# Nine builds of packed activation tiles moved ahead of the three small joined pairs, and the middle pair mirrored in PSUM

## The chip, the cores and the metric

One core of a Trainium2 chip runs the whole kernel. The metric is device microseconds (us) of one execution; the kernel before has a median of 871.08 us over three runs (870.98 to 871.84). TensorE is PE, VectorE is DVE, ScalarE is ACT, GpSimd is POOL; SyncE, SP, issues DMAs.

## What is computed

From x (512 rows, 64 columns) the reference forms all columns, all products of two different columns and all products of three: 64 + 2,016 + 41,664 features. It multiplies them by W (43,744 x 512), adds a bias, normalizes each row (layer norm) and applies ReLU.

```python
pw = x[:, pairs[:, 0]] * x[:, pairs[:, 1]]
tp = x[:, trips[:, 0]] * x[:, trips[:, 1]] * x[:, trips[:, 2]]
feats = jnp.concatenate([x, pw, tp], axis=1)
h = feats @ W + b
...
return jax.nn.relu(hn)
```

## The kernel before

**The work.** The triples that begin with column i are x_i times a run of pair products. So the kernel multiplies tiles of 128 pair products (the stationary operand, four column blocks of 128 batch rows) with tiles of 128 rows of W (512 columns), sums them in PSUM, and multiplies the sum by x_i when it drains the bank into `acc` in SBUF. Such a set with one i is a *group*. Every operand is split into a high and a low part (`a_hi`, `a_lo`, `w_hi`, `w_lo`), and each product is three matmuls (lines 1022 to 1024): high x high, high x low, low x high.

**Units.** All of PE's work after its start is a list of 328 *units*, in one order that every engine follows. A unit is one tile of W or two; each is split once on ACT (line 835, the cast to `w_hi`) and once on DVE (line 909, `w_lo`), into a ring of eight slots. In the part that matters here a unit is 12 matmuls. The first groups run alone; then come thirteen large *joined pairs* (pairs 0 to 12, up to unit 267), and from unit 268 on the tail that this change touches. A joined pair takes two groups together as a 2 x 2 block product with seven products in place of eight: P1, P5, P2, P6, P3, P7, P4, here in the order of issue. They need sums of W tiles (T1 to T4, DVE, line 926). In some pairs one group has a further tile, unit "tile" (E), ahead of P4.

**Banks.** PSUM has eight banks, and a unit writes two (a product) or four (a tile), by `BANK` (line 120): P1, P6, P7 in 0 and 1; P5, P3 in 2 and 3; P2 and the extra tile's first half in 4 and 5; P4 and its second half in 6 and 7. Before P6 can start PE waits until P1's banks are drained, before P7 until P6's are, before P3 until P5's are. A drain is one DVE instruction for each bank, line 936. Drains of a small pair stand in DVE's order two units after their unit, those of a stretch of packed tiles three units.

**The tail.** The features that fill no whole tile are *packed* into 36 tiles with ragged rows. Their products were formed earlier and stored in DRAM (`q_list`). Units 268 to 327 are four *stretches* of nine packed tiles with three *small pairs* between them (pairs 13, 14, 15, each of seven products and one extra tile):

- stretch 0: units 268 to 276; pair 13: 277 to 284
- stretch 1: units 285 to 293; pair 14: 294 to 301
- stretch 2: units 302 to 310; pair 15: 311 to 318
- stretch 3: units 319 to 327, into banks 0 to 3; the sums of the last six are taken bank by bank, and the layer norm of each row block follows (line 982 on).

Stretches 0 to 2 write banks 4 to 7. In pair 13, for example, the units are P1 277, P5 278, P2 279, P6 280, P3 281, P7 282, extra tile 283, P4 284; in pair 14 P6 is 297, P3 298, P7 299, P4 301.

**Builds.** Two packed tiles at a time (18 builds, numbers 0 to 17; build n holds packed tiles 2n and 2n + 1) are loaded from `q_list` (line 702, 512 KB), cast to `a_hi` on ACT (line 790) and completed as `a_lo` on DVE (line 902), in columns of `a_hi` and `a_lo` that older tiles have left free. `BUILD_AT` (line 426) says ahead of which unit's split DVE makes a build: five units before the first packed tile that needs it. ACT makes its half two units earlier in its own order (`ACT_LEAD`, line 450), after a wait for the load and for PE to be done with the columns (`place_free`, line 543). With this rule the builds fall at units 258, 260, 266, 269, 271, **281, 283, 285**, 287, **297, 299, 301**, 303, 305, **315, 317, 319** and 321; the nine in bold lie within a small pair, or at the first unit behind it.

**SP's queue.** For each packed tile n SP first issues, in the middle of a stretch, the five loads of the next small pair (line 667, 2.3 MB), which wait for the splits of the units that used their slots last; then any loads of builds that are due; then the tile's rows of W (line 677, several small DMAs). A load of a build waits for the build that used its buffer, four earlier:

```python
while d < TWOS and BUILD_AT["two", d - TWO_SLOTS] + 4 <= PACK_UNIT[n]:
    load_two(d)
    d += 1
load_pack(n)
```

So what stands behind such a wait in SP's queue, rows of W among it, waits too.

Of the kernel before, what the change touches and what calls it, by code (L numbers as in the profile page):

```python
# [15 lines left out]
BT = BATCH // P  # L16
# [103 lines left out]
BANK = {"P1": 0, "P6": 0, "P7": 0, "P5": 2, "P3": 2, "P2": 4, "P4": 6}  # L120
SOURCE = {"P1": "B11", "P5": "B12", "P2": "B21", "P6": "B12", "P3": "B22", "P7": "B11", "P4": "B12"}
OPENS = ("P1", "P5", "P2")
ONE = D
# [17 lines left out]
class Unit:  # L141
# [7 lines left out]
    pack: int = -1  # L149
    banks: tuple = ()  # L150
    opens: bool = False
    t: int = 0
    ring_free: int = 0
    bank_free: tuple = ()
# [12 lines left out]
class Add:  # L167
# [11 lines left out]
JOINED = [(20, 27), (19, 23), (18, 22), (13, 17), (12, 16), (14, 21), (11, 15),  # L179
          (9, 10), (7, 8), (6, 5), (4, 3), (2, 1), (0, -1)]  # L180

BIG = len(JOINED)
# [26 lines left out]
UNITS, LOADS, DRAINS, ADDS = [], [], [], []  # L209
# [7 lines left out]
_bank_drain = [0] * 8  # L217
# [23 lines left out]
def add_drain(unit, bank, m, column, lead=2):  # L241
    DRAINS.append(Drain(unit, bank, m, column, lead))
    _bank_drain[bank] = len(DRAINS)
# [32 lines left out]
PAIR_FIRST = []  # L276
def joined_pair(_q):
    global _regions, _t_count
    _i, _k = JOINED[_q]
    _c = chunks_of(_q)  # L280
    _extra = min(tiles_of(_i), CAP) - 2 * _c
    SUM[_q] = D + 1 + _q
    PAIR_FIRST.append(len(UNITS))
    _shift = 3 if _c == 2 else 0
    if 0 < _q < BIG and chunks_of(_q - 1) > 2:
        _regions = {"B11": _regions["B22"], "B12": _regions["B21"], "B21": _regions["B11"], "B22": _regions["B12"]}
    _at = {kind: base + _shift for kind, base in _regions.items()} if _q < BIG else LATE_AT
    _load = {}
    for _kind, _g in (("B11", _i), ("B12", _k), ("B21", _i), ("B22", _k)):
        _load[_kind] = add_load(_kind, range(_at[_kind], _at[_kind] + _c), group=_g, chunks=_c)  # L290
    _places = [CHUNKS * (n + 1) - 1 for n in range(_extra)] if _q < BIG else LATE_EXTRA[:_extra]
    if _extra:
        _load["E"] = add_load("E", _places, group=_i, e=2 * _c + _extra, n=_extra)

    _lead = 3 if _c > 2 else 2
    _last = {}
    _split = {}
    for _what in ("P1", "P5", "P2", "P6", "P3", "P7", "E", "P4"):
        if _what == "E":
            for _n in range(_extra):  # L300
                _u = add_unit("tile", _load["E"], _places[_extra - 1 - _n], 1, tiles=(2 * _c + 1 + _n,),
                              banks=(4, 5, 6, 7), opens=False)
                if _n == 0:
                    UNITS[_u].bank_free = (0, 0, *_bank_drain[6:8])
                _last["E"] = _u
            continue
        for _at0, _w in widths(_c):
            _raw = _at[SOURCE[_what]] + _at0
            _u = add_unit(_what, _load[SOURCE[_what]], _raw, _w, chunk=_c - _at0,
                          banks=(BANK[_what], BANK[_what] + 1),  # L310
                          opens=_at0 == 0 and (_what in OPENS or (_what == "P4" and not _extra)))
            _split[_what, _at0] = _u
            if _what in ("P6", "P7", "P3") and _at0 == 0:
                UNITS[_u].bank_free = tuple(_bank_drain[b] for b in UNITS[_u].banks)
            _last[_what] = _u
        if _q == BIG - 1:
            LAST_PAIR[_what] = len(UNITS)

        for _of, _done, _half, _col in (("P1", "P1", 0, _i), ("P5", "P5", 1, _k), ("P6", "P6", 0, _k),
                                        ("P3", "P3", 0, _k), ("P7", "P7", 1, SUM[_q])):  # L320
            if _done == _what:
                for _m in range(2):
                    add_drain(_last[_of], BANK[_of] + _m, 2 * _half + _m, ONE if _col < 0 else _col, _lead)
        if _what == ("P7" if _extra else "P2") and not _extra:
            for _m in range(2):
                add_drain(_last["P2"], 4 + _m, _m, ONE if _i < 0 else _i, _lead)
    if _extra:
        for _m in range(2):
            add_drain(_last["E"], 4 + _m, _m, ONE if _i < 0 else _i, _lead)
    for _m in range(2):  # L330
        add_drain(_last["P4"], 6 + _m, 2 + _m, ONE if _i < 0 else _i, _lead)

    for _what, _of, _to, _other, _lo in (("T1", "P5", "B12", "B11", None), ("T2", "P6", "B12", "B22", "P5"),
                                         ("T3", "P7", "B11", "B12", "P1"), ("T4", "P4", "B12", "B21", "P6")):
        for _at0, _w in widths(_c):
            _add = Add(_what, _q, _at[_to] + _at0, _at[_other] + _at0, _w, unit=_split[_of, _at0])
            _add.lo = 0 if _lo is None else _split[_lo, _at0] + 1
            _add.loads = {"T1": (_load["B11"], _load["B12"]), "T2": (_load["B22"],), "T3": (),
                          "T4": (_load["B21"],)}[_what]

            if _what in ("T3", "T4"):
                _add.after = UNITS[_split["P6" if _what == "T3" else "P7", _at0]].t
            _t_count += 1
            UNITS[_split[_of, _at0]].t = _t_count
            ADDS.append(_add)
    for _kind, _of in (("B11", "P7"), ("B12", "P4"), ("B22", "P3")):
        for _s in range(_at[_kind], _at[_kind] + _c):
            _slot_lo[_s] = _last[_of] + 1
    for _s in range(_at["B21"], _at["B21"] + _c):
        _slot_lo[_s], _slot_t[_s] = _last["P2"] + 1, _t_count  # L350
    for _s in _places:
        _slot_lo[_s] = _last["E"] + 1
# [11 lines left out]
STRETCH = PACKS // (len(JOINED) - BIG + 1)  # L364
FINAL_BANK = 0
PACK_UNIT = {}
for _n in range(PACKS):
    _s = _n % RINGS
    _stretch, _within = divmod(_n, STRETCH)
    _bank = FINAL_BANK if _stretch == len(JOINED) - BIG else BT  # L370
    PACK_UNIT[_n] = len(UNITS)
    _load0 = add_load(f"K{_n % 8}", [_s], pack=_n)
    _u = add_unit("pack", _load0, _s, 1, pack=_n, banks=tuple(range(_bank, _bank + BT)), opens=_within == 0)
    _slot_lo[_s] = _u + 1
    if _within == STRETCH - 1 and _bank != FINAL_BANK:
        for _m in range(BT):
            add_drain(_u, _bank + _m, _m, ONE, 3)
        joined_pair(BIG + _stretch)
# [10 lines left out]
def landed(load):  # L389
# [17 lines left out]
BUILD_AT = {("K", 2): 8, ("S", 1): 9,  # L407
            ("T", PT): 12, ("T", PT - 1): 13, ("S", 2): 13, ("T", PT - 2): 15, ("T", PT - 3): 16,
            ("K", 3): 22, ("S", 3): 24, ("K", 4): 25, ("K", 5): 28, ("S", 4): 29,
            ("S", 5): 33, ("K", 6): PAIR_FIRST[1] + 4, ("S", 6): PAIR_FIRST[2] + 6}  # L410
# [12 lines left out]

STORE_LAG = 5
for _n in range(TWOS):
    BUILD_AT["two", _n] = PAIR_FIRST[BIG - 1] + (11, 13, 19)[_n] if _n < 3 else PACK_UNIT[2 * _n] - 5
BUILDS_BEFORE = {}
for _b in BUILDS[SELECTED:]:
    BUILDS_BEFORE.setdefault(BUILD_AT[_b], []).append(_b)
# [23 lines left out]
def build(nc, x, x_t, sel, w, b, gamma, beta, out):  # L453
    ctx = ExitStack()
    with ctx:
# [548 lines left out]
        def _(pe):  # L1004
# [27 lines left out]
            begun = set()  # L1032
            built = free = 0
            for u, unit in enumerate(UNITS[:N_UNITS - LAST]):
# [22 lines left out]
                if unit.what in ("tile", "pack"):  # L1057
                    hi, lo = tile_place(unit.tiles[0]) if unit.what == "tile" else pack_place(unit.pack)

                    if unit.what == "tile" and unit.banks == (4, 5, 6, 7) and UNITS[u - 1].what == "P7":  # L1060
                        begun -= {6, 7}
                    for m in range(BT):
                        bank = unit.banks[m]
                        if unit.bank_free[m] > free:
                            free = unit.bank_free[m]
                            pe.wait_ge(drained, free)
                        last = three(bank, columns(hi, m), columns(lo, m), unit.ring, bank not in begun, False)
                        begun.add(bank)
                else:
                    s = A_SLOT[unit.what]  # L1070
                    for k in range(unit.width):
                        c = unit.chunk - 1 - k
                        for m in range(2):
                            bank = unit.banks[m]
                            if unit.bank_free[m] > free:
                                free = unit.bank_free[m]
                                pe.wait_ge(drained, free)
                            cols = slice(m * P, (m + 1) * P)
                            last = three(bank, a_hi[:, c, s, cols], a_lo[:, c, s, cols], unit.ring + k,
                                         bank not in begun, False)  # L1080
                            begun.add(bank)
                last.then_inc(w_used, 1)

            for m in range(BT):
                for u in range(N_UNITS - LAST, N_UNITS):
                    unit = UNITS[u]
# [33 lines left out]
```

## Time and profile before

| | |
|---|---|
| median of three runs | 871.08 us (870.98 to 871.84) |
| the profiled execution's own time | 872.2 us |
| its span, first to last instruction | 870.4 us |
| PE busy | 855.4 us, 98% |
| DVE busy | 753.4 us, 87% |
| ACT busy | 323.7 us, 37% |
| mean granted clock of PE | 0.994 of full speed |

The profile is of one execution. PE's matmuls are pipelined: one lasts 0.39 us in the trace, and the next starts before it ends, so lost time is read from the steps between starts. Idle time of an engine that is not the bottleneck costs nothing. A bracket behind a row of a timeline holds the idle time of the engine ahead of that row, and what ended it.

### The profile page before, as it was taken

The numbers are of one execution on the slowest core, as the hardware profiler recorded it, in microseconds if no ns is written. First come the engines' busy times: TensorE is split into PE (matmuls) and PEld (weight loads), VectorE is DVE, ScalarE is ACT, GpSimd is POOL, SyncE is SP. The second block draws the span as 40 slices with busy tenths as digits, with TensorE's granted clock in tenths as the row PEclk, the third lists the DMA queues.
The fourth block names the chain that finished last, engine by engine and source line by source line (L and its number), as shares of the span: only waits on it lengthen the run. The fifth ranks groups of instructions, "written<-read, shape, count | busy, mean of one in ns | idle before, by whom it ended". The sixth has DMA issues, their size and how long they took to land.

```text
span 870.4 us, 10621 instructions
## 1 busy us (share of the span) xinstructions
PE 855.4 (98%) x3742; PEld 704.7 (81%) x3742; DVE 753.4 (87%) x923; ACT 323.7 (37%) x376; POOL 6.1 (1%) x23
## 2 busy tenths in 40 slices
PE   7999899999999999999999999999999999999996
PEld 6888788888888888888888888888888888777885
DVE  5998998998898989879988898898979858587796
ACT  2432233433343334334343333333334424242431
POOL 2000000000000000000000000000000000000000
PEclk8999999999999999999999999999999999999999
DMA  9969400423547574835819358363281352718501
GB/s 264 295 214 315 149 24 14 158 94 112 195 118 222 154 252 132 267 98 184 263 61 362 85 178 270 108 243 89 91 318 56 120 164 76 239 66 258 143 1 48
DMA packets 78141, 141.40 MB, mean 162 GB/s; under 512 B 9321, under 2 KB 9577, under 8 KB 78089
## 3 DMA queue, kind: packets, MB, share of 16 engines
q1 hardware_dynamic: 65833, 117.86, 43.1%
q10 hardware_dynamic: 12256, 22.88, 7.7%
q8 instruction: 29, 0.48, 0.2%
q14 instruction: 23, 0.19, 0.1%
HBM read 126.09 MB, written 14.61 MB: 162 GB/s over the span
## 4 chain that ended last, share of the span: by engine, by line
PE 90%; DVE 6%; issue 2%; DMA 1%; ACT 0%; ACTq 0%; DVEq 0%
PE psum L1022 30%; PE psum L1024 30%; PE psum L1023 30%; DVE acc L936 3%; DVE w_lo L909 1%; DMA w_raw<-w 1%; PE psum L1042 1%; DVE a_lo L902 1%; DVE w_raw L926 0%; PE psum L1047 0%; ACT w_hi L835 0%; ACT prod L846 0%; DVE stats L988 0%; DVE acc L987 0%; DVE sums L894 0%
## 5 line engine op out<-in xcount | busy, mean ns | idle before, releaser
L1022 PE MATMUL psum<-w_hi,a_hi 128*128 128x512 f32 x1234 | 480.7, 390 | 3.6 <-DVE acc L936 3.6
L1023 PE MATMUL psum<-w_lo,a_hi 128*128 128x512 f32 x1234 | 480.1, 389 | 0.0
L1024 PE MATMUL psum<-w_hi,a_lo 128*128 128x512 f32 x1234 | 480.1, 389 | 0.0
L835 ACT CAST w_hi<-w_raw 128x1024 fp32r<-128x1024 f32 (+1 forms) x328 | 286.8, 891 | 484.3 <-PE psum L1024 301.6
L909 DVE TENSOR_TENSOR w_lo<-w_raw,w_hi 128x1024 fp32r<-128x1024 f32 (+1 forms) x328 | 330.5, 1018 | 72.7 <-ACT w_hi L835 72.1
L1022 PEld LDWEIGHTS psum<-w_hi,a_hi 128*128 128x128 f32 x1234 | 231.6, 188 | 54.5 <-DVE w_lo L909 3.3
L1024 PEld LDWEIGHTS psum<-w_hi,a_lo 128*128 128x128 f32 x1234 | 231.6, 188 | 48.2
L1023 PEld LDWEIGHTS psum<-w_lo,a_hi 128*128 128x128 f32 x1234 | 231.6, 188 | 47.8
L936 DVE SCALAR_TENSOR_TENSOR acc<-psum,scale,acc 128x512 f32<-128x512 f32 x296 | 206.6, 746 | 28.7 <-PE psum L1024 28.3
L926 DVE TENSOR_TENSOR w_raw<-w_raw 128x1024 f32<-128x1024 f32 (+1 forms) x136 | 155.3, 1142 | 1.2 <-DMA w_raw<-w 0.7
L881 DVE TENSOR_TENSOR prod<-left,right 128x512 f32<-128x512 f32 (+1 forms) x50 | 34.2, 685 | 0.0
L790 ACT CAST a_hi<-prod 128x1024 fp32r<-128x1024 f32 (+1 forms) x9 | 7.8, 863 | 19.3 <-DVE prod L881 19.2
L790 ACT CAST a_hi<-sums 128x1024 fp32r<-128x1024 f32 x6 | 6.3, 1052 | 17.0 <-DVE sums L896 17.0
L902 DVE TENSOR_TENSOR a_lo<-left,a_hi 128x1024 fp32r<-128x1024 f32 (+2 forms) x11 | 12.3, 1123 | 0.0
L790 ACT CAST a_hi<-left 128x1024 fp32r<-128x1024 f32 (+2 forms) x11 | 10.6, 971 | 0.0
L902 DVE TENSOR_TENSOR a_lo<-right,a_hi 128x1024 fp32r<-128x1024 f32 x8 | 9.7, 1218 | 0.0
L902 DVE TENSOR_TENSOR a_lo<-prod,a_hi 128x1024 fp32r<-128x1024 f32 (+1 forms) x9 | 8.8, 981 | 0.0
L790 ACT CAST a_hi<-right 128x1024 fp32r<-128x1024 f32 x8 | 8.4, 1049 | 0.0
L902 DVE TENSOR_TENSOR a_lo<-sums,a_hi 128x1024 fp32r<-128x1024 f32 x6 | 7.3, 1222 | 0.0
L1042 PE MATMUL psum<-w_hi,a_hi 128*128 128x512 f32 x8 | 4.5, 556 | 2.5 <-DVE a_hi L864 2.5
L987 DVE TENSOR_TENSOR acc<-psum,acc 128x512 f32<-128x512 f32 x4 | 2.7, 687 | 4.7 <-PE psum L1024 4.7
L1007 PE MATMUL psum<-w_lo 128*128 128x512 f32 x8 | 3.8, 649 | 1.9 <-DVE w_lo L943 1.9
(47 smaller groups left out, 66.2 us busy)
## 6 DMA issues: line engine op xcount, KB each, us to landing
w_raw<-w SPq DMA_DIRECT2D x16, 1536.0 KB, 10.4
w_raw<-w SPq DMA_DIRECT2D x12, 1024.0 KB, 6.6
w_raw<-w SPq DMA_DIRECT2D x14, 768.0 KB, 5.5
w_raw<-w SPq DMA_DIRECT2D x8, 1280.0 KB, 8.3
w_raw<-w SPq DMA_DIRECT2D x18, 512.0 KB, 7.4
q_list<-prod ACTq DMA_DIRECT2D x35, 256.0 KB, 2.6
left<-q_list SPq DMA_DIRECT2D x9, 512.0 KB, 9.6
p_list<-prod ACTq DMA_DIRECT2D x16, 256.0 KB, 6.9
```

The costliest lines, as they stand in the source:

```text
L790: last = nc.scalar.copy(hi, src)
L835: nc.scalar.copy(w_hi[0:rows, unit.ring:unit.ring + unit.width, :], w_raw[0:rows, unit.raw:unit.raw + unit.width, :]).then_inc(hi_ready, 1)
L881: nc.vector.tensor_tensor(prod[0:rows, prod_slot(f), :], left[0:rows, s, :], right[0:rows, s, :], ALU.mult).then_inc(prod_ready, 1)
L902: last = nc.vector.tensor_tensor(lo, src, hi.bitcast(F32), ALU.subtract)
L909: nc.vector.tensor_tensor(w_lo[0:rows, unit.ring:unit.ring + unit.width, :], w_raw[0:rows, unit.raw:unit.raw + unit.width, :], w_hi[0:rows ...
L926: nc.vector.tensor_tensor(to, first, second, ALU.subtract).then_inc(t_ready, 1)
L936: nc.vector.scalar_tensor_tensor(out=acc[:, at.m, :], in0=psum[:, at.bank, :], scalar=scale[:, at.m, at.column:at.column + 1], in1=acc[:, ...
L1007: nc.tensor.matmul(psum[:, SELECT_BANK + 3, :], warm[:, 0:P], warm, start=True, stop=True)
L1022: nc.tensor.matmul(psum[:, bank, :], hi, wh, start=start, stop=False, skip_group_check=True)
L1023: nc.tensor.matmul(psum[:, bank, :], hi, wl, start=False, stop=False, skip_group_check=True)
L1024: return nc.tensor.matmul(psum[:, bank, :], lo, wh, start=False, stop=stop, skip_group_check=True)
L1042: nc.tensor.matmul(psum[:, unit.banks[m], :], columns(hi, m), wk[:, unit.ring, :], start=unit.opens and k == 0, stop=False, skip_group_che ...
```

## The change

A build whose place falls within a small pair, from one unit before its first to eight units after it, is moved to two units before the pair, where the last packed tiles of the stretch ahead are. That is builds 5, 6, 7 to unit 275, builds 9, 10, 11 to unit 292 and builds 14, 15, 16 to unit 309. ACT's halves and SP's loads follow, as both are placed by `BUILD_AT`. Pair 14 uses the banks mirrored (a bank's number with 4 added or taken away: P1 in 4 and 5, P5 in 6 and 7, P2 in 0 and 1, and so on), and the stretches of packed tiles alternate: stretches 0 and 2 in banks 4 to 7, stretches 1 and 3 in banks 0 to 3. The rest of the diff hands the changed bank numbers through.

```diff
--- before.py
+++ after.py
@@ -149,6 +149,7 @@
     pack: int = -1
     banks: tuple = ()
     opens: bool = False
+    extra: bool = False
     t: int = 0
     ring_free: int = 0
     bank_free: tuple = ()
@@ -293,21 +294,24 @@
         _load["E"] = add_load("E", _places, group=_i, e=2 * _c + _extra, n=_extra)
 
     _lead = 3 if _c > 2 else 2
+
+    _flip = 4 * ((_q - BIG) % 2) if _q >= BIG else 0
+    _bank = {what: bank ^ _flip for what, bank in BANK.items()}
     _last = {}
     _split = {}
     for _what in ("P1", "P5", "P2", "P6", "P3", "P7", "E", "P4"):
         if _what == "E":
             for _n in range(_extra):
                 _u = add_unit("tile", _load["E"], _places[_extra - 1 - _n], 1, tiles=(2 * _c + 1 + _n,),
-                              banks=(4, 5, 6, 7), opens=False)
+                              banks=tuple(range(_bank["P2"], _bank["P2"] + BT)), opens=False, extra=True)
                 if _n == 0:
-                    UNITS[_u].bank_free = (0, 0, *_bank_drain[6:8])
+                    UNITS[_u].bank_free = (0, 0, *_bank_drain[_bank["P4"]:_bank["P4"] + 2])
                 _last["E"] = _u
             continue
         for _at0, _w in widths(_c):
             _raw = _at[SOURCE[_what]] + _at0
             _u = add_unit(_what, _load[SOURCE[_what]], _raw, _w, chunk=_c - _at0,
-                          banks=(BANK[_what], BANK[_what] + 1),
+                          banks=(_bank[_what], _bank[_what] + 1),
                           opens=_at0 == 0 and (_what in OPENS or (_what == "P4" and not _extra)))
             _split[_what, _at0] = _u
             if _what in ("P6", "P7", "P3") and _at0 == 0:
@@ -320,15 +324,15 @@
                                         ("P3", "P3", 0, _k), ("P7", "P7", 1, SUM[_q])):
             if _done == _what:
                 for _m in range(2):
-                    add_drain(_last[_of], BANK[_of] + _m, 2 * _half + _m, ONE if _col < 0 else _col, _lead)
+                    add_drain(_last[_of], _bank[_of] + _m, 2 * _half + _m, ONE if _col < 0 else _col, _lead)
         if _what == ("P7" if _extra else "P2") and not _extra:
             for _m in range(2):
-                add_drain(_last["P2"], 4 + _m, _m, ONE if _i < 0 else _i, _lead)
+                add_drain(_last["P2"], _bank["P2"] + _m, _m, ONE if _i < 0 else _i, _lead)
     if _extra:
         for _m in range(2):
-            add_drain(_last["E"], 4 + _m, _m, ONE if _i < 0 else _i, _lead)
+            add_drain(_last["E"], _bank["P2"] + _m, _m, ONE if _i < 0 else _i, _lead)
     for _m in range(2):
-        add_drain(_last["P4"], 6 + _m, 2 + _m, ONE if _i < 0 else _i, _lead)
+        add_drain(_last["P4"], _bank["P4"] + _m, 2 + _m, ONE if _i < 0 else _i, _lead)
 
     for _what, _of, _to, _other, _lo in (("T1", "P5", "B12", "B11", None), ("T2", "P6", "B12", "B22", "P5"),
                                          ("T3", "P7", "B11", "B12", "P1"), ("T4", "P4", "B12", "B21", "P6")):
@@ -367,12 +371,12 @@
 for _n in range(PACKS):
     _s = _n % RINGS
     _stretch, _within = divmod(_n, STRETCH)
-    _bank = FINAL_BANK if _stretch == len(JOINED) - BIG else BT
+    _bank = BT if _stretch % 2 == 0 else FINAL_BANK
     PACK_UNIT[_n] = len(UNITS)
     _load0 = add_load(f"K{_n % 8}", [_s], pack=_n)
     _u = add_unit("pack", _load0, _s, 1, pack=_n, banks=tuple(range(_bank, _bank + BT)), opens=_within == 0)
     _slot_lo[_s] = _u + 1
-    if _within == STRETCH - 1 and _bank != FINAL_BANK:
+    if _within == STRETCH - 1 and _stretch < len(JOINED) - BIG:
         for _m in range(BT):
             add_drain(_u, _bank + _m, _m, ONE, 3)
         joined_pair(BIG + _stretch)
@@ -423,7 +427,12 @@
 
 STORE_LAG = 5
 for _n in range(TWOS):
-    BUILD_AT["two", _n] = PAIR_FIRST[BIG - 1] + (11, 13, 19)[_n] if _n < 3 else PACK_UNIT[2 * _n] - 5
+    _at = PAIR_FIRST[BIG - 1] + (11, 13, 19)[_n] if _n < 3 else PACK_UNIT[2 * _n] - 5
+
+    for _q in range(BIG, len(JOINED)):
+        if PAIR_FIRST[_q] - 2 < _at <= PAIR_FIRST[_q] + 8:
+            _at = PAIR_FIRST[_q] - 2
+    BUILD_AT["two", _n] = _at
 BUILDS_BEFORE = {}
 for _b in BUILDS[SELECTED:]:
     BUILDS_BEFORE.setdefault(BUILD_AT[_b], []).append(_b)
@@ -1057,8 +1066,8 @@
                 if unit.what in ("tile", "pack"):
                     hi, lo = tile_place(unit.tiles[0]) if unit.what == "tile" else pack_place(unit.pack)
 
-                    if unit.what == "tile" and unit.banks == (4, 5, 6, 7) and UNITS[u - 1].what == "P7":
-                        begun -= {6, 7}
+                    if unit.extra and UNITS[u - 1].what == "P7":
+                        begun -= set(unit.banks[2:])
                     for m in range(BT):
                         bank = unit.banks[m]
                         if unit.bank_free[m] > free:
```

## Rows read from the trace of the kernel before

**Rows 1.** The page: the span, and busy us, share and instructions of PE.

```profile
span 870.4 us, 10621 instructions
...
PE 855.4 (98%) x3742; PEld 704.7 (81%) x3742; DVE 753.4 (87%) x923; ACT 323.7 (37%) x376; POOL 6.1 (1%) x23
```

**Rows 2.** Windows, small pairs: us; busy PE, PEld, DVE, ACT, POOL; clock; DMA.

```profile
...
722.00:746.00 24.00, 23.81 (x104) 19.18 (x103) 24.00 (x31) 10.08 (x12) 0.00 (x0) 1.00 0.45 150
...
769.00:794.00 25.00, 23.74 (x104) 19.10 (x103) 24.86 (x31) 9.89 (x12) 0.00 (x0) 1.00 0.45 145
...
817.00:839.00 22.00, 22.00 (x99) 18.23 (x98) 21.83 (x27) 11.10 (x16) 0.00 (x0) 1.00 0.07 18
```

**Rows 3.** Line 1022 from 690 to 839: count, ns min/median/max, first and last start.

```profile
...
L1022 PE MATMUL psum<-w_hi,a_hi x216: 389/389/499, 689.8 to 838.7; 128*128 128x512 f32 x108
```

**Rows 4.** Timeline of PE: start us, us, line, operation [idle before].

```profile
...
744.86 0.40 PE L1024 MATMUL psum<-w_hi,a_lo 128*128 128x512 f32 x1
745.44 0.49 PE L1022 MATMUL psum<-w_hi,a_hi 128*128 128x512 f32 x1 [0.19 <-DVE acc L936]
...
754.87 0.39 PE L1024 MATMUL psum<-w_hi,a_lo 128*128 128x512 f32 x1
755.20 0.50 PE L1022 MATMUL psum<-w_hi,a_hi 128*128 128x512 f32 x1
...
781.63 0.39 PE L1024 MATMUL psum<-w_hi,a_lo 128*128 128x512 f32 x1
...
782.31 0.39 PE L1024 MATMUL psum<-w_hi,a_lo 128*128 128x512 f32 x1
783.34 0.47 PE L1022 MATMUL psum<-w_hi,a_hi 128*128 128x512 f32 x1 [0.64 <-DVE acc L936]
...
792.72 0.39 PE L1024 MATMUL psum<-w_hi,a_lo 128*128 128x512 f32 x1
793.73 0.50 PE L1022 MATMUL psum<-w_hi,a_hi 128*128 128x512 f32 x1 [0.62 <-DVE acc L936]
```

**Rows 5.** Timeline of DVE in pairs 13 and 14: builds (L902) and drains (L936).

```profile
...
740.98 1.22 DVE L902 TENSOR_TENSOR a_lo<-right,a_hi 128x1024 fp32r<-128x1024 f32 x1
...
744.63 1.41 DVE L936 SCALAR_TENSOR_TENSOR acc<-psum,scale,acc 128x512 f32<-128x512 f32 x2
...
773.19 1.22 DVE L902 TENSOR_TENSOR a_lo<-left,a_hi 128x1024 fp32r<-128x1024 f32 x1
...
779.04 1.22 DVE L902 TENSOR_TENSOR a_lo<-right,a_hi 128x1024 fp32r<-128x1024 f32 x1
...
782.45 1.40 DVE L936 SCALAR_TENSOR_TENSOR acc<-psum,scale,acc 128x512 f32<-128x512 f32 x2
...
791.19 1.22 DVE L902 TENSOR_TENSOR a_lo<-left,a_hi 128x1024 fp32r<-128x1024 f32 x1
...
792.92 1.41 DVE L936 SCALAR_TENSOR_TENSOR acc<-psum,scale,acc 128x512 f32<-128x512 f32 x2
```

**Rows 6.** Timeline of DVE ahead of pairs 13 and 15: splits behind idle time.

```profile
...
720.35 1.23 DVE L909 TENSOR_TENSOR w_lo<-w_raw,w_hi 128x1024 fp32r<-128x1024 f32 x1 [2.60 <-ACT w_hi L835]
...
803.58 0.69 DVE L909 TENSOR_TENSOR w_lo<-w_raw,w_hi 128x512 fp32r<-128x512 f32 x1 [2.45 <-ACT w_hi L835]
```

**Rows 7.** Timeline of ACT: casts of weights (L835) and of a build (L790).

```profile
...
706.98 0.62 ACT L835 CAST w_hi<-w_raw 128x512 fp32r<-128x512 f32 x1 [2.48 <-DMA w_raw<-w]
...
753.80 0.62 ACT L835 CAST w_hi<-w_raw 128x512 fp32r<-128x512 f32 x1 [10.37 <-DMA w_raw<-w]
...
784.09 1.05 ACT L790 CAST a_hi<-left 128x1024 fp32r<-128x1024 f32 x1
```

**Rows 8.** Timeline of SP: loads of the third small pair, load of build 16.

```profile
...
788.30 2.88 SPq L667 DMA_DIRECT2D w_raw<-w  x5
...
792.44 0.40 SPq L702 DMA_DIRECT2D left<-q_list  x1
```

**Rows 9.** Loads of builds (line 702) from 650 on, issue to landing.

```profile
...
DMA to landing us min/median/max: 3.5/4.3/10.6
```

## The prediction

> **What bounds the kernel now.** I read the page first, to see which engine fills the span: TensorE (PE) is busy 98% of 870.4 us [rows 1]. So what can be won is the time in which PE does not issue at its pitch. The pitch stands in the PE timeline: 781.63 to 782.31 are three matmuls, so 0.227 us each [rows 4]. One line of the source view then gives the whole loss of the stretch that the change touches: the 216 matmuls of line 1022 start from 689.8 to 838.7, and as each is every third matmul that is 645 steps in 148.9 us. At the pitch it would be 146.2 us. **So 2.7 us is all that PE loses from the last large pair to the end of the third small pair, and the ceiling of any repair there** [rows 3].
>
> Where it sits, the PE timeline shows [rows 4]; each loss is the step between two starts less 0.227. At 745.44 (unit 285, which began six matmuls earlier at 743.6; third quarter of the first packed tile after pair 13) 0.35, at 783.34 (start of unit 299, P7 of pair 14) 0.80, at 793.73 (unit 302, third quarter of the first packed tile after pair 14) 0.78; all three are put down to a drain on line 936. At 755.20 (unit 289) 0.10, in the stretch of packed tiles. That is 2.03 of the 2.7; the rest must lie in short steps, which I take to go with these stalls (PE starting up again behind each). Spread over them: 0.6 at unit 285, 0.9 at 299, 0.9 at 302, 0.2 at 289, 2.6 in all, the last tenth left out as the rounding of the pitch.
>
> Then the windows by stage, to see who makes PE wait [rows 2]. In the first two small pairs VectorE (DVE) is busy 24.00 of 24 us and 24.86 of 25; in the third 21.83 of 22, where PE loses nothing. A small pair is 96 matmuls, 96 x 0.227 = 21.8 us, so DVE with 24 us of work is longer than PE. The stretches between are the opposite: DVE waits there for weights.
>
> The DVE timeline says what queues ahead of the late drains [rows 5]. In pair 13 the third build of the pair (740.98, 1.22 us) stands before the drains at 744.63. In pair 14 the builds at 773.19 and 779.04 stand before the P6 drain at 782.45, which unit 299 waits for, though PE was done with P6 before it began P3, at about 779.8 (782.54 less 2.72, a unit's twelve matmuls). And the build at 791.19 stands before the drain at 792.92 that frees bank 6 for unit 302.
>
> **The change, part by part.** Nothing is computed more or less: no matmul, drain, build or DMA is added. Eighteen tile pairs are still built.
>
> (a) Builds 5, 6, 7 move from units 281, 283, 285 to 275; 9, 10, 11 from 297, 299, 301 to 292; 14, 15, 16 from 315, 317, 319 to 309. ScalarE (ACT) casts run two units earlier in its own queue: ahead of units 273, 290, 307. Builds 8, 12, 13 and 17 stay.
>
> *What each pair sheds on DVE.* A build is 1.22 us, a little less back to back (two drains together are 1.41); I take 1.15 [rows 5]. Three are 3.4 us. DVE's work falls to 20.6 in pair 13, 21.5 in pair 14 and 18.4 in pair 15 [rows 2], all below PE's 21.8. Its waits for PE in a pair cost something too, so I walked the three stalls. Unit 299: the drain at 782.45 had two builds ahead of it within the pair, 2.3 us, and would start at 780.2, its first bank free at 780.9; PE wants it at 782.54. Gone, with 1.6 us to spare. Unit 285: the P4 unit before it ends on PE near 743.6, one drain is 0.7 (two are 1.41 at 744.63), so bank 6 is free at 744.3; PE reaches the third quarter at 743.6 + 6 x 0.227 = 744.9. Gone. Unit 302: the build at 791.19 stays (it is build 12), but with three others gone it runs about 2.4 us sooner and PE's own P4 sets the drain, as at 285. Gone. Together 0.6 + 0.9 + 0.9 = 2.4 us.
>
> *What they cost where they go.* On DVE three builds ahead of unit 275's split take 3.4 us, to about 713.4; DVE then has an idle gap of 2.60 us before the split at 720.35, which waits for a ring slot that PE frees, and smaller gaps before it [rows 6]. Nothing of the 3.4 reaches 720.35. Ahead of unit 292 DVE has more than 6 us of idle around the wait for unit 289's weights, since ACT's cast there sat 10.37 us on a DMA [rows 7]. Ahead of 309 a gap of 2.45 stands before one split alone [rows 6]. So I cost them at nothing; if that cover were gone, 3.4 us per stretch less the lead PE has there.
>
> *On ACT* a cast is 1.05 us [rows 7]. Ahead of unit 273 three take 3.1 us, in the idle 2.48 us before the cast at 706.98 that waits for weights: that cast slips by about 0.5 to 707.4, its split to 708.7, and PE takes unit 273 at 711.0 (743.6 less twelve units of 2.72). Nothing. Ahead of 290 the third cast must also wait until PE has finished unit 285, whose columns it overwrites, about 746.3; ACT was idle until 753.80 anyway. Queued behind it are only later units' casts. Ahead of 307 ACT also waits for weights, as DVE's split of that unit at 803.58 sat 2.45 us on ACT's cast [rows 6]; the critical operand there is build 16's load, priced below.
>
> (b) SyncE's (SP's) queue moves too. The load of tile pair d is placed by the slot of build d - 4 and waits for it. Loads 9, 10, 11 now go out together ahead of packed weights 9 instead of one before each of 9, 11 and 13, and 13, 14, 15 together ahead of weights 18. Load 11 used to go out behind the second pair's loads, and is now ahead of them. The last of each three waits for a build that ends near 713 instead of 742.2 (the build at 740.98), and near 760 instead of shortly before 788 (760 is an estimate: unit 292 is split behind it and PE takes it at 755.20 + 3 x 2.72 = 763.4). So **SP is held less**: the loads of the third small pair went out at 788.30 [rows 8], right behind load 15; they will now wait for their real condition, the split of unit 301, some 3 to 4 us sooner. The packed weights behind them come sooner by the same, which removes the 0.2 at unit 289 as well, and keeps the weights ahead of a PE that arrives earlier. Sum 2.4 + 0.2 = 2.6.
>
> How much a bunch of three loads delays what is behind it is not shown; the nearest rows are landings of such loads, 3.5 to 10.6 us after issue [rows 9]. Issued by 713, even 10.6 plus the weights behind them ends near 730, and unit 285's weights are needed by 742 (PE takes it at 743.6, a cast and a split before). From below nothing is to be gained there, as no one waits. I take nothing.
>
> The Trainium skill, "DMA: Bandwidth & Descriptors", section "Queues, rings and completion order", says that on each DMA engine a queue's descriptors are consumed in ring order, which speaks against bunching: packed weights come behind 1.5 MB. By that rule they are late by the bunch's transfer time; by the rows just read nobody needs them so early, and the sum is the same by both. The spread of 3.5 to 10.6 us for loads of one size [rows 9] agrees with the rule, and where it weighs is rival B below, in which a load that is needed stands behind five others.
>
> (c) Mirroring: pair 14 uses banks 4 to 7 where 13 and 15 use 0 to 3 and the reverse; the second stretch of packed tiles opens on banks 0 to 3. After it, unit 285 and unit 302 open on banks whose last drain was that of P7 and P3, two units further back. It issues nothing. Its worth alone would be the stalls at 285 and 302, up to 1.5 us; but (a) removes the same ones, so it adds nothing to the sum. Inside a pair P7 still follows P6 in the same banks, so the stall at 299 is none of its doing.
>
> **Sum**: 2.6 us off the profiled execution's 872.2 gives 869.6, with all gain ahead of the last stretch, whose PE work and closing chain are unchanged. That execution is 1.1 above the median of 871.08, so the median goes to 868.5.
>
> **Rivals.** *A: the weights take over.* PE arrives sooner at unit 289, whose split in the trace was ready just as PE came (755.20). If its weights land no sooner, the 0.6 won at 285 is lost there again and the 0.2 stays: 1.8 won, 869.3. If unit 307's weights were late too, some tenths more, to 869.7. For it: ACT waited on DMA ahead of 753.80 for 10.37 us [rows 7]. Against: SP's hold was by the very builds that move.
>
> *B: slower, by the load of pair 16.* This load still waits for build 12, which stays in its slot. It went out at 792.44 [rows 8]; I expect about 790.0. ACT now needs it ahead of unit 307 instead of unit 317, and ten units' casts queue behind it. With the longest landing, 10.6, it is there at 800.6; a cast of 1.05, unit 307's cast of 0.62 and its split of 0.69 [rows 6, 7] make 803.0. PE wants unit 307 at 795.2 (six matmuls after 793.73) + 4 x 2.72 - 2.6 = 803.5. So half a microsecond is left at worst and 7 at best. For the kernel to be slower by 0.2% it must land over 0.5 + 2.6 + 1.7 = 4.8 us after that, 15.4 from its issue; then the time is 872.9. No row shows such a landing, but the pair's five loads are just ahead of it.
>
> *C: it doesn't do what it says.* If the moved builds can't run in their new slots because a load or place is late, DVE stands there and does the same work in the pair: 871.1, within 0.2%. Against it: loads 5 to 7 stand in SP's queue ahead of packed weights 5, which ACT had at 706.98 [rows 7], so at least the first pair's operands were there in time.
>
> **How the numbers follow.** 0.2% (1.74 us) is about what a measurement of this kernel can tell from no change. Forecast 0.77: all four losses go, 868.5. A 0.12, B 0.05, C 0.06. A lies on the bound at 1.8, so I give half of it to faster and half to same; with a little of the forecast's own spread faster is 0.81, same 0.14, slower 0.05. The lower end of the range: the ceiling of 2.7 and some tenths for the spread of the medians (870.98 to 871.84), 867.9. The upper end takes in A, 870.2. What is left out is most of C and B.
>
> **What would show it.** In the changed profile no PE row from 690 to 840 should name line 936 as releaser, and the 216 matmuls should span 146.3. DVE in the first two pairs' windows should fall to about 21 us, with three builds in a row before units 275, 292 and 309. The packed weights' cast at 753.80 should come some 3 us sooner, and SP should issue three loads of line 702 in a row near 713 and 760. I am wrong if PE waits for DVE's split (line 909) at 275, 289, 292, 307 or 309: then the builds or the weights are late in their new place; at 307 with a load of line 702 as releaser of ACT, it is B.

## The result, and the profile after

The changed kernel has a median of 868.85 us over 8 runs (867.47 to 869.36), the kernel before, run beside it, 871.38 (870.42 to 872.72): ratio 0.9968, 95% interval 0.9959 to 0.9977. That is 2.5 us less; 868.5 was predicted.

The new file has nine lines more ahead of the engines' code, so line 1022 of before is 1031 now, and in the same way 936 is 945 (drain), 909 is 918 (split), 902 is 911 (build on DVE), 790 is 799 and 835 is 844 (casts on ACT), 702 is 711, 667 is 676 and 677 is 686 (SP).

The page of the changed kernel, then the source view of line 1031 over the same 216 matmuls as in [rows 3], with what PE waited for there:

```profile
span 866.7 us, 10625 instructions
...
PE 855.2 (99%) x3742; PEld 705.9 (81%) x3742; DVE 753.7 (87%) x923; ACT 323.2 (37%) x376; POOL 6.2 (1%) x23
```

```profile
L1031 PE MATMUL psum<-w_hi,a_hi x216: 389/389/389, 688.9 to 835.1; 128*128 128x512 f32 x108
...
its engine sat idle before it (us, times) until:
who waited for it (us, times):
```

The 216 matmuls take 146.2 us where they took 148.9 [rows 3], and the list of what PE waited for is empty. 645 steps of 0.2267 are 146.2: PE runs at its pitch through all of it, and the whole 2.7 us is won.

The span fell by 3.7 and not by 2.7. The other 1.0 is not the change's: it lies in the first 20 us, where no instruction was touched. PE's timeline there (line 1042, in after 1051: matmuls of the program's start), a row of before and then two of after:

```profile
15.63 0.63 PE L1042 MATMUL psum<-w_hi,a_hi 128*128 128x512 f32 x1
```

```profile
13.07 0.63 PE L1051 MATMUL psum<-w_lo,a_hi 128*128 128x512 f32 x1
...
14.96 0.39 PE L1051 MATMUL psum<-w_hi,a_hi 128*128 128x512 f32 x1
```

Matmuls that last 0.63 us start every 0.43 us there, nearly twice the later pitch of 0.227; before has a granted clock of 0.50 of full speed from 9.5 to 14 us, the lower of the clock's two levels (1.2 GHz). PE begins this work at 10.38 in before, after 2.47 us of idle time, and at 9.95 in after; the step falls to 0.227 at about 16.3 in before and 14.7 in after. So 0.4 of the 1.0 is a later start, and the rest goes with the longer stay at the long step. The mean granted clock of the first 20 us, 0.83 for before and 1.00 for after, does not say this: the matmuls of after step at 0.43 us too until 14.7. Why these two executions differ is open.

DVE's timeline in and around the pairs answers to [rows 5] and [rows 6]:

```profile
707.90 1.22 DVE L911 TENSOR_TENSOR a_lo<-left,a_hi 128x1024 fp32r<-128x1024 f32 x1
709.04 2.36 DVE L911 TENSOR_TENSOR a_lo<-right,a_hi 128x1024 fp32r<-128x1024 f32 x2
...
719.40 1.23 DVE L918 TENSOR_TENSOR w_lo<-w_raw,w_hi 128x1024 fp32r<-128x1024 f32 x1 [1.93 <-ACT w_hi L844]
...
742.79 1.41 DVE L945 SCALAR_TENSOR_TENSOR acc<-psum,scale,acc 128x512 f32<-128x512 f32 x2 [0.71 <-PE psum L1033]
...
778.30 1.41 DVE L945 SCALAR_TENSOR_TENSOR acc<-psum,scale,acc 128x512 f32<-128x512 f32 x2
```

The three builds stand in a row at 707.9, and of the idle 2.60 us ahead of the split of P2 1.93 is left. The drains of P4 in pair 13 now start at 742.79, with DVE idle for 0.71 us until PE is done: it is DVE that waits for PE. The drain of P6 in pair 14 starts at 778.30, its first bank is free near 779.0, and PE takes P7 at 780.7: 1.6 us to spare. The windows of the first two pairs answer to [rows 2]:

```profile
722.00:746.00 24.00, 24.00 (x108) 19.88 (x107) 21.84 (x29) 7.01 (x10) 0.00 (x0) 1.00 0.39 121
769.00:794.00 25.00, 25.00 (x112) 20.72 (x111) 23.26 (x30) 10.41 (x13) 0.00 (x0) 1.00 0.46 150
```

ACT and SP answer to [rows 7] and [rows 8], first ACT's timeline, then SP's:

```profile
746.36 0.62 ACT L844 CAST w_hi<-w_raw 128x512 fp32r<-128x512 f32 x1 [8.38 <-DMA w_raw<-w]
...
794.47 1.06 ACT L799 CAST a_hi<-left 128x1024 fp32r<-128x1024 f32 x1 [0.57 <-PE psum L1033]
```

```profile
709.15 0.38 SPq L711 DMA_DIRECT2D left<-q_list  x1
710.28 1.50 SPq L711 DMA_DIRECT2D right<-q_list  x2
...
731.08 8.08 SPq L676 DMA_DIRECT2D w_raw<-w  x5
...
753.32 0.39 SPq L711 DMA_DIRECT2D left<-q_list  x1
754.46 1.50 SPq L711 DMA_DIRECT2D right<-q_list  x2
...
777.32 8.08 SPq L676 DMA_DIRECT2D w_raw<-w  x5
...
788.88 0.38 SPq L711 DMA_DIRECT2D left<-q_list  x1
```

The three loads go out in a row, twice. The weights of unit 289 are cast at 746.36 and no longer at 753.80; about 1 us of that is the earlier start of this execution. Ahead of unit 307 ACT did wait, 0.57 us, but for PE to be done with the columns and not for load 16, which landed 3.9 us after its issue at 788.88.

### The profile page after: what moved, and what is told of

Read it like the earlier page. It is cut to its first block, busy times and chain, and to the rows that moved or that the text cites. A ratio compares the mean times of both kernels' runs of the same rounds, so it can differ in the third digit from the quotient of the medians.

```text
span 866.7 us, 10625 instructions
## 1 busy us (share of the span) xinstructions
PE 855.2 (99%) x3742; PEld 705.9 (81%) x3742; DVE 753.7 (87%) x923; ACT 323.2 (37%) x376; POOL 6.2 (1%) x23
## 4 chain that ended last, share of the span: by engine, by line
PE 96%; DVE 2%; DMA 1%; issue 0%; ACT 0%; ACTq 0%; DVEq 0%
PE psum L1031 32%; PE psum L1033 32%; PE psum L1032 32%; DVE acc L945 1%; DMA w_raw<-w 1%; PE psum L1051 1%; PE psum L1056 0%; DVE w_lo L918 0%; DVE a_lo L911 0%; ACT w_hi L844 0%; ACT prod L855 0%; DVE stats L997 0%; DVE acc L996 0%; DVE sums L903 0%; DVE sums L901 0%
## 5 line engine op out<-in xcount | busy, mean ns | idle before, releaser
L1031 PE MATMUL psum<-w_hi,a_hi 128*128 128x512 f32 x1234 | 480.2, 389 | 2.2 <-DVE acc L945 2.2
L1031 PEld LDWEIGHTS psum<-w_hi,a_hi 128*128 128x128 f32 x1234 | 231.7, 188 | 50.8 <-DVE w_lo L918 3.0
L799 ACT CAST a_hi<-sums 128x1024 fp32r<-128x1024 f32 x6 | 6.3, 1051 | 15.8 <-DVE sums L905 15.8
```

The lines of the kernel that those rows point to most:

```text
L799: last = nc.scalar.copy(hi, src)
L1031: nc.tensor.matmul(psum[:, bank, :], hi, wh, start=start, stop=False, skip_group_check=True)
```

## The experiments

The measure in all runs is the span of the same 216 matmuls, in one profiled execution of each kernel; before it is 148.9 us, at PE's pitch 146.2. It does not contain the start of the program, which differs from execution to execution.

**Without the mirror.** Edit to the changed kernel:

```diff
-    _flip = 4 * ((_q - BIG) % 2) if _q >= BIG else 0
+    _flip = 0
...
-    _bank = BT if _stretch % 2 == 0 else FINAL_BANK
+    _bank = FINAL_BANK if _stretch == len(JOINED) - BIG else BT
```

> The change without the mirrored banks. Theory (the moved builds carry everything, as DVE's queue ahead of the drains was the whole wait): the 216 matmuls from unit 266 to unit 319 span 146.2 to 146.4 us, no PE wait on a drain, median within 0.5 of the changed kernel's 868.85. Rival (the mirror carries the stalls at units 285 and 302): these come back, 0.6 and 0.9, so 147.8 us and about 870.3.

868.35 us median, ratio to before 0.9959 (0.9947 to 0.9972), and in the source view:

```profile
L1031 PE MATMUL psum<-w_hi,a_hi x216: 389/389/479, 688.7 to 835.0; 128*128 128x512 f32 x108
```

146.3 us. The one trace of the missing mirror is a step of 0.3 us instead of 0.227 at bank 6 of unit 302. The moved builds carry the change; in the medians the mirror is not seen (0.9959 without it, 0.9968 with it, their intervals overlapping).

**The mirror alone.** The nine builds stay in their old places:

```diff
-        if PAIR_FIRST[_q] - 2 < _at <= PAIR_FIRST[_q] + 8:
+        if False:
```

> The kernel before with the mirrored banks alone, builds in their old places. Theory: the waits at 285 and 302 go (1.5 us), the one at 299 (P7 behind P6, same banks) stays at 0.8 to 0.9, and what is won at 285 is lost again at unit 289, whose weights land no sooner; net 0.8 to 1.0 won, the 216 matmuls span 147.9 to 148.1, median about 870.5. Rival (the weights don't bite, the mirror keeps its full 1.5): 147.4 and 869.9. If the mirror were half of the change's gain by itself and adds to the moves, x1 must also be slower by as much.

870.74 us median, ratio 0.9991 (0.9980 to 1.0001), not told from no change. The source view of the 216 matmuls, and PE's and ACT's timelines at unit 289:

```profile
L1031 PE MATMUL psum<-w_hi,a_hi x216: 389/389/504, 688.4 to 837.2; 128*128 128x512 f32 x108
```

```profile
754.47 0.50 PE L1031 MATMUL psum<-w_hi,a_hi 128*128 128x512 f32 x1 [1.33 <-DVE w_lo L918]
```

```profile
753.07 0.62 ACT L844 CAST w_hi<-w_raw 128x512 fp32r<-128x512 f32 x1 [11.03 <-DMA w_raw<-w]
```

148.8 us, 0.1 less than before. The waits at 285 and 302 are gone and the one at 299 stayed, as both sides had it; but unit 289 lost 1.6 us, twice what the theory gave. PE came there 0.6 us sooner, and the weights landed 0.7 us later, counted from unit 265, than in the profile of before. ACT's row names the cause: it cast unit 289's weights at 753.07, after 11.03 us of waiting for the DMA.

**The mirror, with the loads behind the weights.** The same, and loads 9 to 17 of the builds two units later in SP's queue:

```diff
-                while d < TWOS and BUILD_AT["two", d - TWO_SLOTS] + 4 <= PACK_UNIT[n]:
+                while d < TWOS and BUILD_AT["two", d - TWO_SLOTS] + (6 if d > 8 else 4) <= PACK_UNIT[n]:
```

> x2 (mirror alone, builds in their old places), with loads 9 to 17 of the builds two units later in SP's queue, so that load 11 stands behind the packed weights of unit 289 and not ahead of them. Theory (the mirror's gain in x2 was lost at unit 289 because its weights came late, behind the second pair's loads and load 11): no stall at 285, 289 and 302, only the one at 299 (0.9), 216 matmuls in 147.0 to 147.3 us, ratio to before about 0.998. Rival (the weights are late because of the pair's 2.3 MB alone): 289 still loses 0.5 or more, 147.6 or more.

869.58 us median, ratio 0.9973 (0.9963 to 0.9983); the source view, and ACT at unit 289:

```profile
L1031 PE MATMUL psum<-w_hi,a_hi x216: 389/389/468, 687.9 to 835.0; 128*128 128x512 f32 x108
```

```profile
748.28 0.62 ACT L844 CAST w_hi<-w_raw 128x512 fp32r<-128x512 f32 x1 [11.29 <-DMA w_raw<-w]
```

147.1 us: only P7's 0.9 is left. With no build moved, SP's order alone brings the weights of unit 289 over 4 us sooner than in the run with the mirror alone and lets the mirror have its 1.5. So what ate the mirror's gain were the weights, and what held those was SP's order. Two things changed in it at once, load 10's wait ahead of the pair's loads and load 11's 512 KB ahead of the weights; this run does not tell them apart. The next one has load 11 right ahead of the weights too, with SP free early, and there they are cast only 0.9 us later than in the changed kernel (747.16, each counted from unit 265); that speaks for the wait.

**The loads in their old places, builds moved.** The whole change, with SP still going by the builds' old places:

```diff
+    LOAD_AT[_n] = _at
...
-                while d < TWOS and BUILD_AT["two", d - TWO_SLOTS] + 4 <= PACK_UNIT[n]:
+                while d < TWOS and LOAD_AT[d - TWO_SLOTS] + 4 <= PACK_UNIT[n]:
```

> The whole change, but SP issues the loads of the builds in the places of the kernel before (load 11 behind the second pair's loads, 13 to 15 spread). Theory (what freed SP is that the builds it waits for are early, not where the loads stand in its queue): unit 289's weights are cast one or two us later than in the changed kernel but still 3 us before PE needs them, no stall, 146.3 us, 868.8. Rival (the early bunch of loads is what brings the weights): the split of unit 289 or 292 is late, PE waits for line 909's counterpart there by 0.3 to 1 us, 146.7 to 147.3 us.

868.47 us median, ratio 0.9960 (0.9948 to 0.9973); the 216 matmuls from 688.8 to 835.0, 146.2 us. Bunching the loads neither wins nor costs. Once the builds that SP waits for are early, the place of their loads costs PE nothing here.

**One pair at a time.** Without the mirror, builds moved ahead of one pair alone (for the first: `for _q in (BIG + 0,):`).

> No mirror; only builds 5, 6, 7 move (ahead of pair 13). Theory: the stall at unit 285 goes (0.6) and so does the 0.2 at unit 289, as SP is freed sooner there; 299 and 302 stay at 0.9 each: the 216 matmuls span 148.0 to 148.2 us. Rival (each pair's gain needs the others'): 148.5 or more.

> No mirror; only builds 9, 10, 11 move (ahead of pair 14). Theory: the stalls at 299 and 302 go (1.8), 285 and 289 stay (0.8): 147.0 to 147.2 us. Rival (the third load arrives too late behind the pair's loads, so the moved builds hold up unit 292): a new PE wait for the split of 292 or 293, 147.5 or more.

> No mirror; only builds 14, 15, 16 move (ahead of pair 15). Theory: nothing to win, as PE lost nothing in that pair: 148.8 to 149.0 us, DVE's slack ahead of PE in the pair grows. Rival (the load of build 16 comes late and ACT is held ahead of unit 307): a new PE wait for the split of 307 to 309, over 149.2.

One execution each. The source views, in this order:

```profile
L1031 PE MATMUL psum<-w_hi,a_hi x216: 387/389/499, 688.7 to 836.7; 128*128 128x512 f32 x108
```

```profile
L1031 PE MATMUL psum<-w_hi,a_hi x216: 387/389/499, 688.4 to 836.1; 128*128 128x512 f32 x108
```

```profile
L1031 PE MATMUL psum<-w_hi,a_hi x216: 387/389/501, 688.8 to 837.7; 128*128 128x512 f32 x108
```

Pair 13 alone 148.0 us, pair 15 alone 148.9 to 149.0: as the theory had both. Pair 14 alone 147.7 was a miss for it: 1.2 won and not 1.8. The lost part is at unit 290, and the rival's cause is not it either, as ACT's and PE's timelines of that run show:

```profile
752.19 0.62 ACT L844 CAST w_hi<-w_raw 128x512 fp32r<-128x512 f32 x1 [10.02 <-DMA w_raw<-w]
752.72 1.05 ACT L799 CAST a_hi<-left 128x1024 fp32r<-128x1024 f32 x1
753.67 1.99 ACT L799 CAST a_hi<-right 128x1024 fp32r<-128x1024 f32 x2
755.56 1.14 ACT L844 CAST w_hi<-w_raw 128x512 fp32r<-128x512 f32 x2
```

```profile
756.96 0.50 PE L1031 MATMUL psum<-w_hi,a_hi 128*128 128x512 f32 x1 [0.35 <-DVE w_lo L918]
```

The three casts ran back to back, waiting for no load. But they stand on ACT between unit 289's weights, which were late here as in the kernel before, and unit 290's cast: 3 us, and unit 290 came late. In the whole change the weights of 289 are there at 746.36 and the same casts end at 749.8. So the cover that the prediction counted on ahead of unit 292 is missing when pair 13's builds stay, and is there when they too move and free SP; the single wins, 0.9, 1.2 and 0, add up to 2.1, not to 2.7.

**The same builds, elsewhere in the pair.** Without the mirror, the nine builds inside the pair in a row: at its third unit (edit `_at = PAIR_FIRST[_q] + 2`), and at its sixth (`+ 5`).

> No mirror; the nine builds stay in the pair but in a row at its third unit (P2: 279, 296, 313), ahead of its drains, where DVE is idle for a ring slot. The pair's count of DVE instructions is that of the kernel before. Theory (what counts is what stands between PE's last matmul and a drain that PE waits for, not the sum of DVE's work in the pair): 1.1 us of the 3.4 stick out of the gap and are worked off by the slack ahead of PE, no drain wait at 285, 299 or 302, 146.3 to 146.8 us. Rival (DVE's sum in the pair against PE's 21.8 us decides): at least half of the losses stay, 147.6 or more.

> As x8, but the nine builds in a row at the sixth unit of the pair (P7: 282, 299, 316), right ahead of the drains of P6 that P7 waits for. Same number of DVE instructions in the pair as in the kernel before and in x8. Theory (the place ahead of a drain decides): PE waits for P6's drains in all three pairs, 1.5 to 3.5 us each, 216 matmuls in 151 to 157 us. Rival (DVE's sum in the pair decides): about the loss of the kernel before, 148.5 to 149.5.

One execution each; the source views, third unit first, and then DVE at the sixth unit of pair 13, with PE's row:

```profile
L1031 PE MATMUL psum<-w_hi,a_hi x216: 389/389/481, 688.4 to 834.8; 128*128 128x512 f32 x108
```

```profile
L1031 PE MATMUL psum<-w_hi,a_hi x216: 387/389/479, 688.8 to 841.2; 128*128 128x512 f32 x108
```

```profile
729.73 1.22 DVE L911 TENSOR_TENSOR a_lo<-left,a_hi 128x1024 fp32r<-128x1024 f32 x1
730.87 2.35 DVE L911 TENSOR_TENSOR a_lo<-right,a_hi 128x1024 fp32r<-128x1024 f32 x2
...
735.41 1.41 DVE L945 SCALAR_TENSOR_TENSOR acc<-psum,scale,acc 128x512 f32<-128x512 f32 x2
```

```profile
736.30 0.47 PE L1031 MATMUL psum<-w_hi,a_hi 128*128 128x512 f32 x1 [1.78 <-DVE acc L945]
```

146.4 us against 152.4, with the same DVE instructions in the pair. At the third unit the builds fill the gap in which DVE waits for a ring slot (they run from 716.86 to 720.35, and DVE goes on with the split without idle time); at the sixth they stand between P6 and its drains, and each of the three pairs loses 2.0 us, pair 15 too, which lost nothing before. With the same sum, the place ahead of a drain decides; how large a sum DVE can carry was not tried.

**The same idea at the head.** In the changed kernel PE still loses 0.64 us at 89.0 and 1.84 at 93.7 to drains (steps between starts less 0.227). There DVE forms sums of pair products for the joined pairs, and their builds, just ahead of the drains of units 26 and 27. They are made by *chunks*, one for each two tiles of a group; no pair is long enough to need chunk 4 before pair 3, or chunk 5 before pair 7. Moved in three steps; the last one:

```diff
-            ("K", 3): 22, ("S", 3): 24, ("K", 4): 25, ("K", 5): 28, ("S", 4): 29,
-            ("S", 5): 33, ("K", 6): PAIR_FIRST[1] + 4, ("S", 6): PAIR_FIRST[2] + 6}
+            ("K", 3): 22, ("S", 3): 24, ("K", 4): 25, ("K", 5): 28, ("S", 4): 31,
+            ("S", 5): 45, ("K", 6): PAIR_FIRST[1] + 4, ("S", 6): PAIR_FIRST[2] + 6}
...
-SUMS_AT = {5: 1, 10: 2, 20: 3, 26: 4, 30: 5, PAIR_FIRST[1] + 8: 6}
+SUMS_AT = {5: 1, 10: 2, 20: 3, 26: 4, 42: 5, PAIR_FIRST[1] + 8: 6}
```

The first step had 30, 34 and 31 for 31, 45 and 42, the second 31, 35 and 32.

> The changed kernel, and the same idea once more where PE still waits for a drain, at 89.0 (0.64) and 93.7 us (1.84): the build of the sums of chunk 4 one unit later (29 to 30), the sums of chunk 5 one unit later (30 to 31), their build one unit later (33 to 34), so that the drains of units 26 and 27 no longer stand behind them on DVE. Theory: both waits go, 2.4 to 2.6 us, median 866.3. Rival (the sums are needed just then, or ACT's cast of the late sums holds up the splits behind it): a new PE wait for a split at unit 31 to 34 takes back 0.5 to 2 us, 867 to 868.5.

867.18 us median, ratio to before 0.9945 (0.9932 to 0.9957). In the trace it won most, not all, of what was expected: the wait at 89 went, the other fell from 1.84 to 0.63, as the build of chunk 4 was now ahead of that drain. Neither theory nor rival had this.

> As x4, with the build of the sums of chunk 4 one unit later still (31), the sums of chunk 5 at 32 and their build at 35. In x4 the wait of 1.84 us was cut to 0.63 at unit 29, because the build of chunk 4 (1.22 us) now stood ahead of the drains of unit 27. Theory: this wait goes too, PE has no drain wait left, 0.6 to 0.7 us below x4: ratio to the kernel before 0.9937 to 0.9940, about 866.0. Rival: the split of unit 32 or 33 is late behind the sums and their cast, 0.3 to 1 us lost there, no better than x4.

867.65 us, ratio 0.9959 (0.9945 to 0.9973), no better than the first step. The drain waits went, but PE's timeline has two new ones for splits, inside pair 0 (below, with a row of DVE's). The build at unit 35 now stood ahead of that pair's splits and drains:

```profile
115.83 0.50 PE L1031 MATMUL psum<-w_hi,a_hi 128*128 128x512 f32 x1 [0.24 <-DVE w_lo L918]
...
119.42 0.50 PE L1031 MATMUL psum<-w_hi,a_hi 128*128 128x512 f32 x1 [0.53 <-DVE w_lo L918]
```

```profile
99.75 1.29 DVE L918 TENSOR_TENSOR w_lo<-w_raw,w_hi 128x512 fp32r<-128x512 f32 x2 [1.09 <-ACT w_hi L844]
```

I had put a build into a small pair, the very thing that the change takes out. But DVE also stood idle for 1.09 us ahead of the split of unit 33, for ACT, which first had to cast the late sums (from 98.15): that is the rival's mechanism, felt by PE only five units later. The two are not told apart, and the last step takes both away.

> As x9, with the sums of chunk 5 at unit 42 and their build at 45, behind the first small pair (pair 0, units 35 to 44) and not ahead of it. In x9 the waits at 89 and 94 us were gone, but 0.4 and 0.7 us were lost at units 38 and 39, because the build at unit 35 stood ahead of that pair's splits and drains. Theory: no drain wait and no late split from 20 us on, 2.6 us less PE loss than the changed kernel, 0.6 below x4 and 1.3 below x9: ratio to the kernel before 0.993 to 0.9945, about 866.1. Rival: the slack ahead of pair 1 (1.3 us at unit 47) does not carry the 1.5 us of sums and 1.2 of the build: 0.3 to 1.5 us lost at units 43 to 55.

865.60 us median (864.84 to 866.81), ratio 0.9934 (0.9920 to 0.9948). The wait view of PE over the whole span shows what is left:

```profile
PE psum L1016 <- DVE w_lo L952: 1.9, 1, 1.9
PE psum L1051 <- DVE a_hi L873: 0.6, 1, 0.6
```

Both are in the first 20 us. From there to PE's last matmul no step is over 0.24 us. This version beats both kernels: 5.7 us under the kernel before, run beside it, and 3.3 under the changed one, which was timed in another set of runs.

## Why the prediction came out right, and which of its steps did not hold

**The ceiling and its parts.** 2.7 us of loss were read from one row, and all of it was won. The four places were the right ones: the pairs one at a time and the mirror alone take them away one by one.

**What removes them.** The walk along DVE's queue was right, and close: the P6 drain of pair 14 was to leave 1.6 us to spare and leaves 1.6. The sentence ahead of it was not a reason: that DVE's sum in a pair falls below PE's 21.8 us. With the same sum at the third unit nearly nothing is lost, and at the sixth 6 us. DVE was to be busy about 21 us in each of the first two windows; it is 21.84 us in the first and 23.26 in the second, since everything runs earlier and the fixed windows now hold build 8 (744.12) and builds 12 and 13 (787.64, 791.29).

**What the moves cost.** Nothing, as forecast, at 275, 292 and 309; but for 292 the reason did not hold. The prediction let ACT's three casts run in the time that ACT "was idle until 753.80 anyway". In ACT's order they stand behind the cast at 753.80, which is unit 289's, and ahead of unit 290's, so that idle time is no cover. The run with pair 14 alone, with unit 289's weights as late as before, lost 0.6 us at unit 290 by these casts. In the whole change nothing is lost, because the weights come sooner by part (b); that the price of nothing came out here was luck.

**SP's queue.** The direction was right and the size too small. The weights' cast was to come some 3 us sooner; it came 7.4 sooner, 6.4 without the earlier start. The loads were to go out near 713 and 760, and went out from 709.2 and 753.3. Of the third pair's five loads four went out from 783.48 on, right behind the split of unit 301 (to 783.42), as forecast; the first went out at 777.32 already. That SP is freed by early builds and not by the place of their loads is shown by the run with the loads in their old places. The ring-order rule of the Trainium skill's "DMA: Bandwidth & Descriptors", section "Queues, rings and completion order", was said not to bite here, and bunched or spread the loads gave 146.2 us. Where an order does matter is in the run with the mirror and the loads behind the weights, though that one changed the waits in SP's queue too.

**The mirror.** It adds 0.1 us to the moves in the trace, where nothing was forecast. Its worth alone was put at up to 1.5; in the kernel before it is 0.1 in the trace, since rival A's mechanism, late weights at unit 289, takes it back. A was a real mechanism of this kernel, only not in the whole change.

**Rival B.** Load 16 went out at 788.88 (790.0 was expected), but ACT's one wait ahead of unit 307 was for PE, 0.57 us; the price named the load as the operand that comes last, and it was the place. The split of unit 307 ends at 796.8, 5.6 us before PE takes it (802.4).

## What to carry to other kernels

Where a matmul engine is nearly full, count its steps against its pitch over a stretch: one row gives the ceiling of any repair. Then look at what an in-order helper engine has queued between the last matmul into a bank and the drain that frees it, and move what is not urgent into the gaps where that engine waits itself; its total of work in the stretch decided nothing here (one total cost 0.1 us in one place and 6.2 in another). Waits come in layers: removing one (the mirror alone) can hand the time to the next, here weights held up in the DMA queue, so take both away before judging either.

## What the runs showed of the hardware that was not expected

The start of one and the same program is not steady. In the eleven profiles whose kernels agree up to unit 265, that unit begins between 687.2 and 689.2 us. The profiles of before and after, which are 1.0 us apart there, differ in when PE began the work behind an early wait (10.38 and 9.95 us) and in when its step fell from 0.43 to 0.227 us; a mean granted clock of 1.00 over the first 20 us stood beside matmuls that stepped at 0.43 up to 14.7 us. A single pair of profiles would have given 3.7 us for this change.

DMA landings behind the same order were not steady to better than some tenths: in the run with the mirror alone the second pair's loads went out 50.8 us after PE began unit 265, as in the kernel before, and the weights of unit 289 were cast 65.4 us after it, against 64.7.
